# Row maxima merged by a masked product, and a reordered end of the cross attention, in an eight-core transformer layer

## What was changed

The merging of the maxima is done otherwise: DVE multiplies `top` with a mask into `apart` (128 x 4 x 4, each partition's value in the columns of its own quarter), one product with `same_query` gives 32 x 16, DVE reduces it to 32 x 4, and one product with `spread` puts it back on 128 partitions. The product now stands behind the scores of the next round in TensorE's order. At the end, the last chunk is summed in two halves (`weigh_last`: rounds 28 and 29, then 30 and 31); of the projections of the first tile of the gated attention, three go one place earlier into the rounds, one is put between the last steps of the cross attention, and three stand behind the second tile's output product (`heads_out(pe, 1)`), which comes at once. The first norm of the gated attention comes some steps earlier. Unchanged lines are marked "..." where they are left out.

```diff
-HEADS_OUT_AT, NORM_SUMS_AT, NORM_AT = (3, 1), (4, 0), (5, 0)
-TURN_NORMED_AT, KEEP_NORMED_AT = (5, 1), (5, 1)
-FILL_AT = {(6, 0): [0], (6, 1): [1], (7, 0): [2, 3], (7, 1): [4, 5], (ROUNDS, 1): [6]}
-KEEP_AT = {(6, 1): [0], (7, 0): [1, 2], (7, 1): [3, 4], (ROUNDS, 1): [5], (ROUNDS, 2): [6]}
+HEADS_OUT_AT, NORM_SUMS_AT, NORM_AT = (3, 0), (3, 1), (4, 1)
+TURN_NORMED_AT, KEEP_NORMED_AT = (5, 0), (5, 0)
+FILL_AT = {(5, 1): [(0, 0), (0, 1)], (6, 0): [(1, 0), (1, 1)], (6, 1): [(2, 0), (2, 1)], (ROUNDS, 2): [(3, 0)], (ROUNDS, 3): [(3, 1)]}
+KEEP_AT = {(6, 0): [0], (6, 1): [1], (7, 1): [2], (ROUNDS, 3): [3]}
 GATES_AT, MASK_AT = (ROUNDS, 1), (6, 1)
-FIRST_SCORES_AT, FIRST_TOPS_AT = {(7, 1): 0, (ROUNDS, 0): 1, (ROUNDS, 3): 2}, {(ROUNDS, 0): 0, (ROUNDS, 1): 1, (ROUNDS, 3): 2}
-FIRST_EXPS_AT = {(ROUNDS, 0): [(0, 0), (0, 1)], (ROUNDS, 1): [(1, 0), (1, 1)], (ROUNDS, 3): [(2, 0), (2, 1)]}
-FIRST_SCALE_AT = {(ROUNDS, 3): [0, 1]}
-FIRST_TURN_AT, FIRST_TURNED_AT = {(ROUNDS, 3): [0, 1]}, {(ROUNDS, 3): [0, 1]}
-FIRST = 2
+FIRST_SCORES_AT, FIRST_TOPS_AT, FIRST_EXPS_AT, FIRST_SCALE_AT = (7, 1), (ROUNDS, 0), (ROUNDS, 0), (ROUNDS, 1)
 IN_HALVES = (UNITS - 2, UNITS - 1)
+REST = [4, 5, 6]
 FILL_AFTER = {1: [0, 1], 2: [2, 3, 4], 3: [5, 6]}
...
     top = [sb(late, f"top{r}", [P, NR]) for r in range(2)]
-    neg_row = [sb(late, f"neg_row{r}", [P, QR]) for r in range(2)]
+    own_quarter, spread = sb(late, "own_quarter", [P, QS_PARTS]), sb(late, "spread", [QR, P])
+    apart = [sb(late, f"apart{r}", [P, QS_PARTS, NR]) for r in range(2)]
+    neg_row = [sb(late, f"neg_row{r}", [QR, NR]) for r in range(2)]
     neg_max = [sb(late, f"neg_max{r}", [P, NR]) for r in range(2)]
...
-        def turn_tops(R):
-            pe.wait_ge(s_read, NR * (R + 1))
+        def tops_side_by_side(R):
+            pe.wait_ge(tops_apart, R + 1)
             if R:
                 pe.wait_ge(neg_kept, R)
-            nc.tensor.matmul(small_bank[0:NR, tops_at], top[R % 2][:, :], ident[:, :], start=True, stop=True).then_inc(tops_turned, 1)
+            nc.tensor.matmul(small_bank[0:QR, tops_at], same_query[:, :], apart[R % 2][:, :, :], start=True, stop=True).then_inc(tops_beside, 1)
...
             pe.wait_ge(neg_ready, R + 1)
-            for a in range(QS_PARTS):
-                last = nc.tensor.matmul(small_bank[a * QR:(a + 1) * QR, spread_at[R % 2]], neg_row[R % 2][0:NR, :],
-                                        ident[0:NR, 0:NR], start=True, stop=True)
-            last.then_inc(neg_spread, 1)
+            nc.tensor.matmul(small_bank[:, spread_at[R % 2]], spread[:, :], neg_row[R % 2][:, :], start=True, stop=True).then_inc(neg_spread, 1)
...
+        def weigh_last(g):
+
+            n = NCHUNK - 1
+            at, pair = place_of_group(n, g) * QR, slot_of(GROUPS * n + g) // 2
+            pe.wait_ge(turned, 2 * (GROUPS * n + g + 2))
+            if g == 0:
+                pe.wait_ge(scaled, n)
+            for t in range(ST):
+                rows = rows_of(t)
+                for r in range(NR):
+                    last = nc.tensor.matmul(out_bank[r * PR:(r + 1) * PR, at:at + 2 * QR],
+                                            V[(B - 1) % 2][0:rows, t, (NPAIR // 2 * (KC - 1) + r) * PR:(NPAIR // 2 * (KC - 1) + r + 1) * PR],
+                                            PT[0:rows, pair, :, r, t * QR:(t + 1) * QR], start=(t == 0), stop=(t == ST - 1))
+            if g:
+                last.then_inc(summed, 1)
+
         def fold_heads(n):
...
             if n == 0:
-                pe.wait_ge(late_loaded, 3 * 16)
+                pe.wait_ge(late_loaded, 2 * 16)
             for g in range(GROUPS):
...
             n, g = divmod(R, GROUPS)
-            turn_tops(R)
             if R + 1 < NROUND:
                 score(R + 1)
+            tops_side_by_side(R)
             spread_tops(R)
...
         score(0)
+        pe.wait_ge(tables_loaded, 3 * 16)
         for R in range(NROUND):
             step(R)
-        n = NCHUNK - 1
         meanwhile(pe, ROUNDS, 0)
-        weigh(n, 0)
-        weigh(n, 1)
+        weigh_last(0)
+        weigh_last(2)
         meanwhile(pe, ROUNDS, 1)
-        fold_heads(n)
+        fold_heads(NCHUNK - 1)
         meanwhile(pe, ROUNDS, 2)
...
         act.dma_start(bk[:, :], dram["bk"]).then_inc(q_loaded, 16)
+        act.dma_start(own_quarter[:, :], dram["own_quarter"]).then_inc(tables_loaded, 16)
+        act.dma_start(same_query[:, :], dram["same_query"]).then_inc(tables_loaded, 16)
+        act.dma_start(spread[:, :], dram["spread"]).then_inc(tables_loaded, 16)
         act.wait_ge(xT_filled, 1)
...
+        def part_tops(R):
+
+            dve.wait_ge(s_read, NR * (R + 1))
+            if R >= 2:
+                dve.wait_ge(tops_beside, R - 1)
+            nc.vector.tensor_tensor(apart[R % 2][:, :, :], top[R % 2][:, :].rearrange("p (x r) -> p x r", x=1).to_broadcast([P, QS_PARTS, NR]),
+                                    own_quarter[:, :].rearrange("p (a x) -> p a x", x=1).to_broadcast([P, QS_PARTS, NR]),
+                                    ALU.mult).then_inc(tops_apart, 1)
+
         def largest(R):
-            dve.wait_ge(tops_turned, R + 1)
+            dve.wait_ge(tops_beside, R + 1)
             if R >= 2:
                 dve.wait_ge(neg_spread, R - 1)
-            nc.vector.tensor_reduce(neg_row[R % 2][0:NR, :], small_bank[0:NR, tops_at].rearrange("p (a q) -> p q a", a=QS_PARTS),
+            nc.vector.tensor_reduce(neg_row[R % 2][:, :], small_bank[0:QR, tops_at].rearrange("q (a r) -> q r a", a=QS_PARTS),
                                     AX.X, ALU.max, negate=True).then_inc(neg_ready, 1)
...
                 logits(R, r)
+            part_tops(R)
             if R:
...
         split_weights(wv, raw_wv, wv_loaded, 16, 2)
+        dve.wait_ge(tables_loaded, 3 * 16)
         for R in range(NROUND):
...
         turn(NROUND - 1, 1)
-        dve.wait_ge(late_loaded, 3 * 16)
+        dve.wait_ge(late_loaded, 2 * 16)
         meanwhile(dve, ROUNDS, 1)
...
-    FILLS = [("k", 0), ("q", 0), ("g", 0), ("v", 0), ("q", 1), ("q", 2), ("q", 3)]
+    FILLS = [("k", 0), ("q", 0), ("g", 0), ("q", 1), ("v", 0), ("q", 2), ("q", 3)]
     ON_ACT = {("k", 0), ("g", 0), ("q", 1), ("q", 3)}
...
             turn_normed(pe, 0)
-        for n in FILL_AT.get((a, f), []):
-            for part in range(2):
-                project(pe, 0, n, part)
-        for m in FIRST_TURN_AT.get((a, f), []):
-            turn(pe, m)
-        if (a, f) in FIRST_SCORES_AT:
-            scores(pe, FIRST_SCORES_AT[a, f])
+        for n, part in FILL_AT.get((a, f), []):
+            project(pe, 0, n, part)
+        if (a, f) == FIRST_SCORES_AT:
+            scores(pe, 0)
...
         heads_out(pe, 1)
+        turn(pe, 0)
+        for i in REST:
+            for part in range(2):
+                project(pe, 0, i, part)
+            if FILLS[i][0] == "v":
+                scores(pe, 1)
+                turn_normed(pe, 1)
+        scores(pe, 2)
         for n in range(1, UNITS + 2):
...
                 scores(pe, n + 2)
-            if FIRST <= n < UNITS:
+            if n < UNITS:
                 turn(pe, n)
...
                 gated_out(pe, n - 2)
-            if n == 1:
-                turn_normed(pe, 1)
             for i in FILL_AFTER.get(n, []):
...
             nc.vector.tensor_copy(ident_r[:, :], ident[:, :]).then_inc(mask_ready, 1)
-        for m in FIRST_SCALE_AT.get((a, f), []):
-            scale(dve, m)
-        if (a, f) in FIRST_TOPS_AT:
-            tops(dve, FIRST_TOPS_AT[a, f])
+        if (a, f) == FIRST_SCALE_AT:
+            scale(dve, 0)
+        if (a, f) == FIRST_TOPS_AT:
+            tops(dve, 0)
...
         norm(dve, 1)
+        for i in REST[:1]:
+            keep_on_vector(dve, 0, i)
+        tops(dve, 1)
+        for i in REST[1:]:
+            if FILLS[i] not in ON_ACT:
+                keep_on_vector(dve, 0, i)
+        scale(dve, 1)
+        tops(dve, 2)
         for n in range(1, UNITS + 2):
...
                 keep_on_scalar(act, 0, n)
-        for m in FIRST_TURNED_AT.get((a, f), []):
-            keep_turned(act, m)
-        for m, part in FIRST_EXPS_AT.get((a, f), []):
-            exponentials(act, m, part)
+        if (a, f) == FIRST_EXPS_AT:
+            for part in range(2):
+                exponentials(act, 0, part)
     def scalar(act, meanwhile):
+        keep_turned(act, 0)
+        for part in range(2):
+            exponentials(act, 1, part)
+        keep_normed(act, 1)
+        for i in REST:
+            if FILLS[i] in ON_ACT:
+                keep_on_scalar(act, 0, i)
+        for part in range(2):
+            exponentials(act, 2, part)
         for n in range(1, UNITS + 2):
-            if FIRST <= n < UNITS:
+            if n < UNITS:
                 keep_turned(act, n)
...
                 keep_out(act, n - 1)
-            if n == 1:
-                keep_normed(act, 1)
             if n + 2 < UNITS:
...
         "same_query": (row[:, None] % QR == np.arange(QR)[None, :]).astype(f),
```

(8 more changed lines are left out.)

## The program it belongs to

```python
x = x + cross_attention(layernorm(x), ctx, bias, ...)    # x (32, 64, 256), ctx (32, 1601, 256), 16 heads of 16
x = x + gated_attention(layernorm(x), Wq, Wk, Wv, Wg, Wo)  # 32 heads of 64, 4 KV heads, 64 tokens
x = x + experts(layernorm(x), ...)                        # 8 experts, top 2, 256 -> 1024 -> 256

# cross attention
logits = einsum('bqhd,bkhd->bhqk', q / 4, k) + bias       # bias (1, 16, 64, 1601)
attn   = softmax(logits, axis=-1)                         # subtracts the maximum of the 1601 keys
ctx    = einsum('bhqk,bkhd->bqhd', attn, v)
out    = einsum('bqhd,hdf->bqf', ctx, wo) + bo
```

## Baseline

| what | value |
|---|---|
| time, median of 3 runs | 355.71 us (355.68 to 357.43) |
| profiled execution, its own time | 358.31 us |
| its span, slowest core | 356.4 us |
| granted TensorE clock by core | 0.957 to 0.971 |
| PE busy | 323.2 us (91%) |
| PEld busy | 273.9 us (77%) |
| DVE busy | 259.4 us (73%) |
| ACT busy | 225.5 us (63%) |
| chain that ended last | PE 82%, DVE 8%, issue 3%, DMA 3% |

### One profiled run, no edit

One profiled execution on the slowest core, in us unless ns is written; L12 is line 12 of the kernel. 1 busy time (PEld: TensorE's weight loads), 2 busy tenths in 40 slices (PEclk: granted clock), 3 DMA queues, 4 the chain that ended last, 5 costly groups with the idle time before them and its releaser, 6 DMA issues.

```text
span 356.4 us, 9952 instructions; the slowest of 8 cores (351.8 to 356.4 us)
## 1 busy us (share of the span) xinstructions
PE 323.2 (91%) x4064; PEld 273.9 (77%) x4064; DVE 259.4 (73%) x619; ACT 225.5 (63%) x664; POOL 37.6 (11%) x38
## 2 busy tenths in 40 slices
PE   1659999999999999997598869999999999999997
PEld 0537877776777778784377647888899999999996
DVE  2534888899979998789965556576248879998862
ACT  2525789887978788786553616548444977865460
POOL 1010054050213204000220001000000000000000
PEclk9966999999999999999589969999999999999999
DMA  6991392030302030005616070006037655664000
GB/s 152 313 298 50 84 342 83 4 90 3 99 4 90 2 99 5 2 2 122 247 23 217 2 243 0 0 3 210 28 120 251 189 181 209 235 237 120 0 2 29
DMA packets 21356, 39.08 MB, mean 110 GB/s; under 512 B 2752, under 2 KB 15168, under 8 KB 21184
## 3 DMA queue, kind: packets, MB, share of 16 engines
q1 hardware_dynamic: 20608, 38.19, 33.3%
q10 hardware_dynamic: 704, 0.27, 0.3%
HBM read 38.19 MB, written 0.26 MB: 108 GB/s over the span
## 4 chain that ended last, share of the span: by engine, by line
PE 82%; DVE 8%; issue 3%; DMA 3%; ACT 1%; SPq 1%; POOL 0%; DVEq 0%; ACTq 0%
PE bank L320 20%; PE bank L1332 11%; PE bank L1293 11%; PE bank L388 7%; PE bank L357 6%; PE bank L788 5%; PE bank L853 4%; DMA raw_c<-in_ctxT 3%; DVE probs L557 3%; PE bank L365 2%; PE bank L1275 2%; PE bank L815 2%; DVE PT L572 2%; PE bank L1315 2%; PE bank L370 2%
## 5 line engine op out<-in xcount | busy, mean ns | idle before, releaser
L496 ACT ACTIVATE probs<-probs,neg_max 128x416 f32<-128x416 f32 x128 | 81.0, 634 | 1.0
L557 DVE CUSTOM_DVE_ANT_0 probs<-bank,bias 128x416 f32<-128x416 f32 x128 | 67.8, 585 | 7.0 <-PE bank L357 5.8
L572 DVE STREAM_TRANSPOSE PT<-probs 128x832 f32<-128x832 f32 x64 | 66.2, 1034 | 7.5 <-PE bank L388 6.7
L1373 ACT ACTIVATE h_raw<-bank,b 128x256 f32<-128x256 f32 x56 | 25.1, 534 | 14.9 <-PE bank L1293 14.9
L357 PE MATMUL bank<-KT,QM 32*32 32x416 f32 x1024 | 33.5, 555 | 0.8 <-ACT KT L474 0.8
L1192 DVE TENSOR_TENSOR w_low<-raw_w,w_high 128x2048 fp32r<-128x2048 f32 x14 | 32.0, 2287 | 1.0 <-ACT w_high L1349 0.8
L1293 PE MATMUL bank<-allT_high,w_high 128*128 128x256 f32 x112 | 31.6, 282 | 0.0
L1332 PE MATMUL bank<-w_high,hT_high 128*128 128x256 f32 x112 | 31.5, 281 | 0.0
L1332 PE MATMUL bank<-w_high,hT_low 128*128 128x256 f32 x112 | 31.4, 281 | 0.0
L1332 PE MATMUL bank<-w_low,hT_high 128*128 128x256 f32 x112 | 31.4, 281 | 0.0
L1293 PE MATMUL bank<-allT_high,w_low 128*128 128x256 f32 x112 | 31.4, 280 | 0.0
(11 more groups left out here) (148 smaller groups left out, 756.3 us busy)
## 6 DMA issues: line engine op xcount, KB each, us to landing
raw_w<-in_w SPq DMA_DIRECT2D x16, 1024.0 KB, 7.2
bias<-in_bias SPq DMA_DIRECT2D x8, 832.0 KB, 13.8
raw_c<-in_ctxT SPq DMA_DIRECT2D x8, 417.0 KB, 5.0
raw_c<-in_ctxT SPq DMA_DIRECT2D x8, 384.0 KB, 4.9
a_wo<-in_a_wo SPq DMA_DIRECT2D x1, 2048.0 KB, 10.3
a_wq<-in_a_wq SPq DMA_DIRECT2D x1, 1536.0 KB, 12.2
b<-in_b SPq DMA_DIRECT2D x1, 1024.0 KB, 4.7
a_wk<-in_a_wk SPq DMA_DIRECT2D x1, 512.0 KB, 5.3
```

The lines of the kernel that those rows point to most:

```text
L496: nc.scalar.activation(probs[R % 2][:, r, :], probs[R % 2][:, r, :], ACT.Exp, bias=neg_max[R % 2][:, r:r + 1], accum_out=total[:, R % TOTA ...
L557: nc.vector.tensor_tensor_reduce(probs[R % 2][:, r, :], score_bank[r][:, 0:ST * QR], bias[:, R % ROUNDS, r, :], 1.0, LOWEST, ALU.add, ALU. ...
L572: nc.vector.transpose(PT[:, slot_of(R) // 2, slot_of(R) % 2, parts, :].rearrange("p r q -> p (r q)"), probs[R % 2][:, parts, :].rearrange( ...
L1373: last = nc.scalar.activation(to[:, half, :], up_bank[q][:, half * TOK:(half + 1) * TOK], ACT.Relu, bias=b1[:, e, 2 * q + half:2 * q + hal ...
```

## Expected

TensorE was taken to bound the kernel nearly everywhere, with its idle time and slow clock at the end of the cross attention to win. 355.7 - 6.5 (end) + 0.3 (rounds) = 349.5 us, range 345.5 to 353.5 us.

## On the chip

Run time went up by 6.0%.

The changed kernel takes 377.29 us (median of 4 runs, 376.88 to 377.68) against 355.69 us before, measured beside it: ratio 1.060, 95% interval 1.056 to 1.064, so 21.6 us slower where 349.5 us was forecast. The profiled execution has a span of 374.4 us on its slowest core, against 356.4 us.

What follows compares the result with a forecast made beforehand.

Steps and rivals of the forecast that it cites:

- PE waits there for DVE about as long as it saves: In the rounds: shorter products offset PE's wait for DVE behind the scores; +0.3 us for all rounds together.
- The forecast's own worst case: Rounds: bared wait costs 0.3 us more per round than saved, 9.6 us over 32, near 359 us; slower chance 0.05.
- DVE gets one small instruction more: In each of 32 rounds DVE gets one small extra instruction; counted within the +0.3 us for all rounds.
- The end, -6.5 us: End of cross attention: heads end about 7 us earlier, fills kept for later waits; -6.5 us after reserving about 2.5.
- What is saved before it arrives at the end: From 218 us on PE is full, 39.41 of 40.00 us, so time saved earlier should shorten the whole kernel.

## Afterwards

### Why the prediction was wrong

The forecast was 349.5 us; the kernel takes 377.3 us instead of 355.7.

**The main cause: the maxima's product was put behind the scores, which bares the way TensorE - VectorE - TensorE in every round.** With that product alone moved back ahead of the scores, the changed kernel took 367.5 us, 3.0% over before instead of 6.0%, so the place of one product costs about 11 of the 21.6 us. Between rounds 1 and 26 the changed kernel needs 135.3 us where the old one needs 124.9, and 127.8 with the product moved back. With the new merging of the maxima alone, at the old end, the kernel took 371.8 us, 4.3% (about 15 us) over the one before; of the 4 us by which that exceeds the 11, 2.9 lie between rounds 1 and 26 (below).

**The step that failed: "PE waits there for DVE about as long as it saves", +0.3 us for all rounds.** The structure was seen: the product, VectorE's reduction and the product that spreads the result over the partitions, in a row. The size was not worked out. Counted from the start of the scores, in one round of the trace, the product starts after 0.91 us, DVE 0.38 us later, the spreading product 0.22 us after that, and the next useful work 0.31 us on, 1.82 us in all. Before, the scores took 0.72 us and the two old steps on TensorE, the turn of the maxima and their spreading, 0.69 us, 1.41 us in all. Of the 0.41 us more, 0.19 are the longer way out of the scores, and 0.22 what product, trip and spreading take beyond the 0.69 us of the old two steps. That looks small, but TensorE is full there: 25 rounds of 0.41 us are 10.3 us, and 10.4 were measured between rounds 1 and 26. The wait for the reduction comes 32 times and sums to 12 us. The forecast's own worst case, 0.3 us a round and 359 us, had the right mechanism and got one chance in twenty.

**"DVE gets one small instruction more" was mis-sized.** The masking takes 0.176 us when alone, and up to 1.96 us where GpSimd is at work. With the product ahead of the scores PE waited 14.4 us for it on one core, 9 times, where the kernel with the old maxima and the same end waited 11.0 us, 7 times, for the plain maxima. The first of these two kernels is 1.7% slower than the second, and 2.8 us of that lie between rounds 1 and 26. In the trace of that core six of the 32 maskings are held up beside GpSimd, for 6.4 us in sum; that these make up the 2.8 us is read from the traces and was not tried alone. The kernels with the mask also need 1.9 to 2.8 us more up to round 1 than the kernel before (34.8 to 35.7 us against 32.9), for a cause that stays open.

**The end, -6.5 us, was right as a mechanism and missed twice in what it set off.** With the old maxima and the new end the kernel took 361.6 us, 1.3% slower than before, instead of 1.8% faster.
- "What is saved before it arrives at the end" left the instructions out. The last sums in two halves are twice as many matmuls in the same time, and in the new order they run beside a load of 2 MB, which before had landed ahead of them. TensorE then stood for 1.8 to 4.6 us with nothing to wait for, while its next block of instructions landed only at the load's end; on every core it had issued 520 to 522 instructions, about two blocks, since the block before, and it went on 1.3 to 1.5 us behind the new one. Holding the load back removed the pause on all cores and gave 0.998 of the time before instead of 1.013; keeping the load and summing whole removed it too. With the load held back the stretch behind the last round is 6.0 us shorter than before, close to the forecast's 6.5.
- Moving the first norm and the first fills (projections of the next stage, put into the rounds) one place earlier was taken as free, and not weighed at all. It costs 3.7 us in rounds 26 to 31: with these put back, and all else of the new end kept, the five rounds took 26.4 us instead of 30.1, and the kernel 355.6 us, 0.4% faster than before. Both repairs in one kernel were not tried. In these rounds DVE sets the pace. With the new places the norm's sums stand on DVE ahead of the scores of round 28, where TensorE then idles 3.6 us instead of 1.7; its clock falls to half speed one round earlier, and the fill for the keys (2.05 us) then stands ahead of the maxima for which DVE waits (2.23 us idle). The same delay of DVE is what starts the 2 MB load late: it is issued when DVE has read the last scores, at 186.52 us on one core instead of 181.06.
- In all kernels with the new end, one score product of the next stage waits 1.8 us for ScalarE's copy of the keys where it waited 0.6 us before. That is read from trace and code and was not tried alone.

The Trainium skill, "Runtime: NRT & Kernel Launch", section "Instruction fetch mechanics", says that an engine's instructions are fetched in blocks of 16 KiB over a DMA queue, at a cost that is mostly hidden. The trace agrees with the block (one packet of 0.02 MB on the instruction queue) and shows where it isn't hidden: behind a load that filled the queues for 7 us.

### What to carry to other kernels

A round trip between engines costs nothing only while its sender has other work in its own program behind it: put the short product first and the long one behind it. Count the bared time once per round, from the start of the last hidden instruction to the start of the next useful one. A place that is moved "earlier" in a loop is earlier for one engine and in the way of another; look for who sets the pace in exactly these rounds, and for what else its delay sets off, such as a load that waits for it. Before many short matmuls, see what load runs beside them: in this case TensorE's own instructions came only when the load was done.

### What the runs showed that was not expected

- A 2 MB load at 91% of the DMA engines' time kept the block of TensorE's instructions out until it was done, and TensorE paused for 2.4 us (core 3), up to 4.6 us on another core. When the load was moved 5 us came back, more than the pause: in the 5.1 us behind it the granted clock was 0.67, which by these two numbers is an estimated 1.7 us more.
- TensorE stood still at the same instruction on all 8 cores, 520 to 522 matmuls and weight loads behind the start of the last block's transfer. With whole sums, 208 fewer of them in that stretch, it did not get there before the load was done.
- An elementwise product of 128 x 16 on DVE took 0.17 us, or 1.91 us beside GpSimd's product of 128 x 834, ending 0.03 us after it. By the Trainium skill, "SBUF — State Buffer", section "Who interferes with whom", a VectorE instruction with two SBUF inputs contends with a GpSimd instruction that reads SBUF. The trace agrees: six of 32 such products on that core are long, each beside GpSimd.
- The two halves of the change are nearly additive in time, 4.3% and 1.3% against 6.0% together.
